# Keys loaded head by head beside the first blocks of queries, and the first tiles of x transposed by TensorE

### What is the reference?

```python
xn = layernorm(x)                                 # x: [8, 2048, 2048] f32, one sequence per core
q, k, v = split(quant(xn) @ wqkv.T)               # 16 query heads, 4 key/value heads of 128
q, k = rope(q), rope(k)
p = softmax(causal(q @ k.T / sqrt(128)))          # a key head serves 4 query heads
s = quant(rmsnorm(p @ v) * norm_w) @ wo.T
g = silu(ffn(xn))                                 # ternary weights, scaled by mean |w|
out = x + s * g
```

### What was edited?

- Tiles 0 to 5 of x are transposed by TensorE (16 transposes into two banks of PSUM) and copied out by ScalarE. Until unit 36 the projection therefore has six banks in place of eight. Tiles 6 to 15 still go by transposing DMA.
- The rotation tables are built after the matmuls of unit 2, in place of ahead of tile 1's quantisation.
- The first two pieces of the gate weights are loaded at unit 29, in place of at the start.
- A key load takes one head. The first range (tiles 0 to 3) is four loads at the same place as before; the second goes beside heads 2, 5, 8, 11 of block 0, the third beside heads 18, 21, 24, 27. The third group of queries is loaded at head 2.
- The first two loads of output weights wait for `pvm` 16, the eighth head of block 0.

```diff
+def unit_bank(i):
+    return i % 6 if i < 36 else i % 8
+PRIOR = {i: max([j for j in range(i) if unit_bank(j) == unit_bank(i)], default=None) for i in range(len(UNITS))}
...
-    start = {3: 4, 5: 5} | {27 + 6 * k: 6 + k for k in range(8)} | {73: 14, 77: 15}
+    start = {4: 4, 6: 5} | {27 + 6 * k: 6 + k for k in range(8)} | {73: 14, 77: 15}
...
+        def load_k(i, g):
+            if g == 0:
+                last = max(n for n, (t, m) in enumerate(UNITS) if t < (4, 8, NT)[i])
+                for j in range(8):
+                    e.wait_ge(s[f"rq_st{j}"].h, stored(last, j) * 16)
             t0, t1 = ((0, 4), (4, 8), (8, NT))[i]
-            dst = at("kTall", KT, NKV * S, BF16).rearrange("p (h n) -> p h n", n=S)[:, :, t0 * 128:t1 * 128]
-            e.dma_start_transpose(dst, qk_d[t0 * 128:t1 * 128, 2048:2560]).then_inc(s[f"kT_in{i}"].h, 16)
+            e.dma_start_transpose(at("kTg", KT + g * 4096, S, BF16)[:, t0 * 128:t1 * 128],
+                                  qk_d[t0 * 128:t1 * 128, 2048 + g * 128:2176 + g * 128]).then_inc(s[f"kT_in{i}"].h, 16)
...
-        load_piece(0)
-        load_piece(1)
...
+                if i == 29:
+                    load_piece(0)
+                    load_piece(1)
                 if i == 87:
                     e.wait_ge(s["mm"].h, UNITS.index((15, 0)) + 1)
                     e.wait_ge(s["xi"].h, NT)
-                    load_k(0)
-                    for k in range(3):
-                        load_q(k)
+                    for g in range(NKV):
+                        load_k(0, g)
+                    load_q(0)
+                    load_q(1)
...
-        load_k(1)
-        load_k(2)
         for item in ATT:
+            if item[0] == "sc" and item[1] in (2, 5, 8, 11):
+                load_k(1, item[1] // 3)
+                if item[1] == 2:
+                    load_q(2)
+            elif item[0] == "sc" and item[1] in (18, 21, 24, 27):
+                load_k(2, (item[1] - 18) // 3)
...
+            if k < 2:
+                e.wait_ge(s["pvm"].h, 16)
...
         for item in QKV:
-            if item[0] == "mm":
+            if item[0] == "X" and item[1] < 6:
+                t = item[1]
+                if t == 0:
+                    e.wait_ge(s["c_ident"].h, 16)
+                e.wait_ge(s["xb"].h, t + 1)
+                for hf in range(2):
+                    if t > 0:
+                        e.wait_ge(s["xev"].h, 2 * t - 1 + hf)
+                    for f in range(8):
+                        mm = e.transpose(banks[6 + hf].ap().bitcast(BF16)[:, f * 128:(f + 1) * 128],
+                                         xb(t)[:, (hf * 8 + f) * 128:(hf * 8 + f + 1) * 128], ident)
+                    mm.then_inc(s["xtm"].h, 1)
+            elif item[0] == "mm":
...
+            elif what == "X" and item[1] < 6:
+                t = item[1]
+                for hf in range(2):
+                    a.wait_ge(s["xtm"].h, 2 * t + hf + 1)
+                    c.done(a.activation(at("xfh", XF + t * 4096 + hf * 2048, 1024, BF16),
+                                        banks[6 + hf].ap().bitcast(BF16), ACT.Copy), s["xev"])
```

More of the change, by code:

```diff
@@ L54 @@
 OLOAD = {(qb, o): max(i for i, (z, n) in enumerate(OLOADS) if n == o and z <= qb) for qb in range(4) for o in range(4)}
+def unit_bank(i):
+    return i % 6 if i < 36 else i % 8
+PRIOR = {i: max([j for j in range(i) if unit_bank(j) == unit_bank(i)], default=None) for i in range(len(UNITS))}
 def qkv_schedule():
-    seq = [("A", 0), ("V", 0), ("B", 0), ("C", 0), ("X", 0), ("mm", 0), ("A", 1), ("V", 1), ("tab",),
+    seq = [("A", 0), ("V", 0), ("B", 0), ("C", 0), ("X", 0), ("mm", 0), ("A", 1), ("V", 1),
            ("B", 1), ("C", 1), ("X", 1), ("mm", 1), ("A", 2), ("V", 2), ("B", 2), ("C", 2), ("X", 2), ("mm", 2),
-           ("A", 3), ("V", 3), ("B", 3), ("C", 3), ("X", 3)]
-    start = {3: 4, 5: 5} | {27 + 6 * k: 6 + k for k in range(8)} | {73: 14, 77: 15}
+           ("tab",), ("A", 3), ("V", 3), ("B", 3), ("C", 3), ("X", 3)]
+    start = {4: 4, 6: 5} | {27 + 6 * k: 6 + k for k in range(8)} | {73: 14, 77: 15}
     k = 0
@@ L394, in psrc, with transposed @@
         return wd_d[p[1] // 2][:, (p[1] % 2) * 1024:(p[1] % 2 + 1) * 1024]
+    def transposed(e, s, t):
+        if t < 6:
+            e.wait_ge(s["xev"].h, 2 * t + 2)
+        else:
+            e.wait_ge(s[f"xT{t % 2}"].h, (t // 2 - 2) * 16)
     def sync_program(e, s):
@@ L449, in sync_program @@
                 load_x(item[1] + 2)
-            elif item[0] == "X":
+            elif item[0] == "X" and item[1] >= 6:
                 t = item[1]
                 e.wait_ge(s["xb"].h, t + 1)
-                if t >= 6:
-                    e.wait_ge(s["mm"].h, max(i for i, u in enumerate(UNITS) if u[0] == t - 6) + 1)
-                    e.wait_ge(s["xf_st"].h, (t - 5) * 16)
+                e.wait_ge(s["mm"].h, max(i for i, u in enumerate(UNITS) if u[0] == t - 6) + 1)
+                e.wait_ge(s["xf_st"].h, (t - 5) * 16)
                 e.dma_start_transpose(at("xft", XF + (t % 6) * 4096, 2048, BF16).rearrange("p (f n) -> p f n", n=128),
@@ L459, in sync_program @@
                 t = item[1]
-                e.wait_ge(s[f"xT{t % 2}"].h, (t // 2 + 1) * 16)
+                transposed(e, s, t)
                 e.dma_start(xf_d[t], at("xft", XF + (t % 6) * 4096, 2048, BF16)).then_inc(s["xf_st"].h, 16)
@@ L638, in gpsimd_program @@
         for k, (qb, o) in enumerate(OLOADS):
-            if k >= 2:
+            if k < 2:
+                e.wait_ge(s["pvm"].h, 16)
+            else:
                 e.wait_ge(s["wom"].h, max(16 * z + 4 * OORDER[z].index(n) for z, n in OLOAD if OLOAD[z, n] == k - 2) + 4)
@@ L701, in tensor_program @@
                 e.wait_ge(s[f"wq_in{m}"].h, 32)
-                e.wait_ge(s[f"xT{t % 2}"].h, (t // 2 + 1) * 16)
-                if i >= 8:
-                    evicted(i - 8)
+                transposed(e, s, t)
+                if PRIOR[i] is not None:
+                    evicted(PRIOR[i])
+                elif i >= 36:
+                    e.wait_ge(s["xev"].h, 12)
                 for f in range(NF):
-                    mm = e.matmul(bank(i % 8), xf(t, f), wq(m, f), start=(f == 0), stop=(f == NF - 1))
+                    mm = e.matmul(bank(unit_bank(i)), xf(t, f), wq(m, f), start=(f == 0), stop=(f == NF - 1))
                 mm.then_inc(s["mm"].h, 1)
@@ L717, in scores @@
                 if h == 0 and qb < 3:
-                    e.wait_ge(s[f"kT_in{qb}"].h, 16)
+                    e.wait_ge(s[f"kT_in{qb}"].h, 64)
                 e.wait_ge(s[f"qh_in{k % 3}"].h, (k // 3 + 1) * 16)
@@ L953, in vector_program @@
                 tables()
-                scale_tables(0)
+                for t in range(3):
+                    scale_tables(t)
             elif what == "B":
@@ L973, in vector_program @@
                 c.done(v.tensor_single_scalar(ax, t1, INV127, ALU.mult))
-                if t > 0:
+                if t > 2:
                     scale_tables(t)
@@ L990, in vector_program @@
                 c.wait()
-                c.done(v.tensor_tensor(t1, bank(i % 8).rearrange("p (h k n) -> p h k n", k=2, n=64),
+                c.done(v.tensor_tensor(t1, bank(unit_bank(i)).rearrange("p (h k n) -> p h k n", k=2, n=64),
                                        bass.AP(ct.tensor, ct.offset, [ct.ap[0], [0, 4], [0, 2], [1, 64]]), ALU.mult))
                 c.done(v.tensor_tensor(t2.rearrange("p (h k n) -> p h k n", k=2, n=64),
-                                       bank(i % 8).rearrange("p (h k n) -> p h k n", k=2, n=64),
+                                       bank(unit_bank(i)).rearrange("p (h k n) -> p h k n", k=2, n=64),
                                        bass.AP(stb.tensor, stb.offset, [stb.ap[0], [0, 4], [0, 2], [1, 64]]),
@@ L1313, in scalar_program @@
                 a.wait_ge(s["spb"].h, t + 1)
-                if t >= 2:
-                    a.wait_ge(s[f"xT{t % 2}"].h, (t // 2) * 16)
+                if 2 <= t < 8:
+                    a.wait_ge(s["xtm"].h, 2 * t - 2)
+                elif t >= 8:
+                    transposed(a, s, t - 2)
                 c.wait()
@@ L1324, in scalar_program @@
                     a.wait_ge(s["vset"].h, 1)
-                    c.done(a.activation(vdst(t), bank(i % 8).rearrange("p (g n) -> p g n", n=128), ACT.Copy,
+                    c.done(a.activation(vdst(t), bank(unit_bank(i)).rearrange("p (g n) -> p g n", n=128), ACT.Copy,
                                         scale=st("c_ax", t)), s["evv"])
```

### What did one profiled run look like?

The page is one execution under the profiler, slowest core; times in us unless marked ns, Lnnn a source line. Parts: engine busy times, 40 slices in busy tenths (PEclk is TensorE's granted clock), DMA queues, the critical chain, the costliest instruction groups (busy, mean ns, idle before and its releaser), DMA issues.

```text
span 3791.9 us, 55452 instructions; the slowest of 8 cores (3762.6 to 3791.9 us)
## 1 busy us (share of the span) xinstructions
PE 3353.6 (88%) x16900; PEld 1578.0 (42%) x16900; DVE 1994.9 (53%) x3087; ACT 1735.8 (46%) x2668; POOL 520.8 (14%) x293
## 2 busy tenths in 40 slices
PE   1899737787784899999999999999999999999999
PEld 0344324444451344444444444444444444444444
DVE  6678435444435766666667777777765121111211
ACT  3156345566762476777666666666652000000000
POOL 1000000000000133333333233333320000000000
PEclk8999868898897999999999999999999999999999
DMA  9569987697778666676656666666647544344441
GB/s 210 135 195 272 208 226 169 181 235 205 198 214 190 212 198 212 198 207 199 207 184 208 204 201 211 204 202 212 200 154 242 144 120 133 109 135 129 104 138 59
DMA packets 485348, 698.44 MB, mean 184 GB/s; under 512 B 265664, under 2 KB 376256, under 8 KB 463424
## 3 DMA queue, kind: packets, MB, share of 16 engines
q1 hardware_dynamic: 449328, 658.72, 58.9%
q0 software_dynamic: 35728, 36.18, 6.6%
HBM read 575.77 MB, written 94.37 MB: 177 GB/s over the span
## 4 chain that ended last, share of the span: by engine, by line
PE 45%; DVE 16%; DMA 16%; ACT 12%; issue 7%; SPq 3%; ACTq 0%; DVEq 0%; POOL 0%; POOLq 0%
PE bank L880 12%; PE quad L880 12%; DMA h<-arena 8%; DVE arena L1150 5%; PE quad L811 5%; PE bank L706 4%; PE quad L706 4%; ACT arena L1284 3%; DMA arena<-wu 3%; PE bank L775 2%; ACT arena L1289 2%; DVE hmx L1143 2%; DMA arena<-woT 2%; DVE arena L1021 2%; PE bank L754 2%
## 5 line engine op out<-in xcount | busy, mean ns | idle before, releaser
L811 PE MATMUL quad<-arena 128*128 128x512 fp8e4 x5120 | 1151.2, 379 | 73.0 <-ACT arena L1380 58.1
L811 PEld LDWEIGHTS quad<-arena 128*128 128x128 bf16 (+1 forms) x5120 | 492.6, 98 | 703.5 <-issue 126.3
L657 POOL TENSOR_TENSOR arena<-arena 128x1024 fp8e4<-128x1024 fp8e4 x240 | 483.5, 2035 | 1054.7 <-DVE arena L1021 582.0
L811 PE MATMUL bank<-arena 128*128 128x512 fp8e4 x2048 | 483.9, 379 | 1.4 <-DVE arena L1200 1.4
L1284 ACT ACTIVATE arena<-arena,wsc 128x1024 int16<-128x1024 f32 x384 | 419.6, 1138 | 82.7 <-DMA arena<-wg 33.8
L880 PE MATMUL bank<-arena 128*128 128x512 fp8e4 x2048 | 444.6, 379 | 0.0
L880 PE MATMUL quad<-arena 128*128 128x512 fp8e4 x2048 | 444.6, 379 | 0.0
L1254 DVE TENSOR_TENSOR arena<-arena 128x512 bf16<-128x512 bf16 x64 | 27.0, 422 | 691.2 <-ACT arena L1438 683.3
L1380 ACT ACTIVATE arena<-quad 128x512 f32<-128x512 f32 x384 | 225.0, 586 | 249.8 <-DVE bank L1225 179.5
L1384 ACT ACTIVATE arena<-quad,c_ag 128x512 bf16<-128x512 f32 x256 | 175.8, 687 | 279.2 <-PE quad L811 174.4
L811 PEld LDWEIGHTS bank<-arena 128*128 128x128 f16 x2048 | 199.9, 98 | 243.8 <-issue 2.3
(11 more groups left out here) (139 smaller groups left out, 3169.3 us busy)
## 6 DMA issues: line engine op xcount, KB each, us to landing
arena<-wd SPq DMA_DIRECT2D x256, 512.0 KB, 5.4
arena<-wg SPq DMA_DIRECT2D x64, 1024.0 KB, 6.6
arena<-wu SPq DMA_DIRECT2D x64, 1024.0 KB, 6.9
arena<-wg SPq DMA_DIRECT2D x128, 512.0 KB, 5.5
arena<-wu SPq DMA_DIRECT2D x128, 512.0 KB, 5.6
h<-arena SPq DMA_DIRECT2D x256, 128.0 KB, 5.6
arena<-h SPq DMA_DIRECT2D x16, 2048.0 KB, 8.4
arena<-woT POOLq DMA_DIRECT2D x20, 1024.0 KB, 26.8
```

The source lines that it names most:

```text
L657: e.tensor_tensor(wb(nb, out, 2 * j, 1024), wb(nb, a, 2 * j, 1024), wb(nb, b, 2 * j, 1024), ALU.subtract, saturate=False).then_inc(s[sem]. ...
L811: mm = e.matmul(bank(dst), xa(p, a, f), wb(nb, b, f), start=(start and f == 0), stop=(f == 7), skip_group_check=not start)
```

### How long did it take before?

| | us |
|---|---|
| median of the runs | 3806.0 |
| lowest run | 3792.07 |
| the profiled execution | 3793.44, span 3791.9 |
| TensorE busy in it | 3353.6 (88%) |
| TensorE busy in 0 to 100 us | 16.4 |
| TensorE busy in 400 to 480 / 480 to 520 / 520 to 560 us | 49.8 / 11.0 / 23.6 |

### What was predicted before the run?

Two stretches of TensorE idling were to shrink, with later stages, bound by TensorE or by pieces per head, passing the shift on: 3793 us less 54 (27 + 27) is about 3739; predicted 3742 us, range 3712 to 3778.

### Did it help?

The kernel now needs 0.51% less time.

The kernel after takes 0.9949 of the time of the kernel before (95% interval 0.993 to 0.9968), some 19 us of 3797. In the profiled executions the slowest core's span goes from 3791.9 to 3770.9 us, and the mean over the eight cores from 3780.2 to 3755.6 us. The profiled execution of after took 3772.45 us. On this machine one die at times runs at a lower clock; such executions are left out of every ratio here.

The account below looks back on a forecast made before the run.

Parts of the forecast that it names:

- the start: Projection's first tiles: with TensorE transposing, the steady run of matmuls begins at about 76 us, 32 earlier; 27 us gained net.
- the hand-over to attention: Between projection and attention: key loads split by heads stop blocking the transfer queue; 27 of 41.8 us gained.
- the 91.6 us of waiting for transposing transfers: Start of the projection: TensorE waits this long for four transposed tiles; with TensorE transposing, no tile queues on a transfer.
- A tile costs 12.94 us: Start: pace per quantised tile; with 13.0 us for the tables, tile 3 is quantised at about 70.5 us.
- I take off 5 us: Start: deduction for matmuls at the low clock and slower supply of tiles 4 and 5, leaving 27 us.
- 27 of 41.8 us: Hand-over: share of TensorE's wait behind ScalarE counted as gained, as some transposes still hold up pieces in blocks 0 and 1.
- the second and third load of keys block the transfer queue: Hand-over: weight pieces wait behind these loads, the last blocking for 30.46 us alone; TensorE loses 41.8 us at once.
- keep away from the first eight heads: Hand-over: the output weights stay clear of these heads of block 0; no separate size given.
- The path to the other side: Blocks 0 and 1: twelve small key transposes block the queue about 5 us each, 60 together; about 3810 us; slower: 0.03.

### Why was the prediction too optimistic: the output weights' 4 MB, and copies in the tiles' chain?

The forecast was 3742 us, from a sum of 54 us (3793 less 54 is 3739): 27 from the start, 27 from the hand-over to attention. The direction was right. The measured ratio is 0.9949, about 19 us; on the mean of the eight cores in the two traces it is 25. (Heads and units are counted from 0; a stretch between two of them is read where VectorE works on them, as the mean of the cores.)

The main cause of the measured outcome: the start carries the gain, and the hand-over wins next to nothing, because 4 MB of output weights, in flight beside the weight pieces that every head waits for, hold the heads back whether the keys are split or not. With the new start alone the kernel took 0.9931 of the time before; with the new hand-over alone 0.9985, an interval that holds 1. With the new start, keys split and the output weights released at the projection's end, as before, it took 0.993: splitting the keys changed nothing that could be measured. In that kernel the stretch from head 2 to head 3 still took 30.4 us, beside 36.0 with whole keys. Releasing the weights after eight heads took 22 us out of that stretch (8.3 us left) and put 21 into the stretch from head 8 to head 11 (38.9 us instead of 17.6). With the release moved to after sixteen heads and nothing else changed, that stretch took 17.3 us, head 15 came 23.6 us earlier and the kernel took 0.9883.

Point by point:

- The start, forecast as 27 us net of a margin of 5, gave 17.0 us at unit 10 of the projection. Its mechanism was right: the 91.6 us of waiting for transposing transfers went, and the chain of tiles took over. Two terms of its sum were mis-sized. "A tile costs 12.94 us" left out that ScalarE now copies the transposed tile between its passes, and waits for TensorE first: tiles 1 and 2 took 15.2 and 14.6 us and tile 3 with the tables 29.0, so tile 3 was quantised at 77.42 instead of 70.5 us, and unit 3's matmuls began at 83.76 instead of 76. With the first two pairs of copies put behind the passes over the next tile, tile 3 was quantised at 71.34 us and unit 10 came 6.4 us earlier. "I take off 5 us" for tiles 4 and 5 and the low clock was short too: on the slowest core the gain shrank from 24.3 us at unit 3's matmuls (108.03 to 83.76) to 16.5 at unit 10. Placing tiles 4 and 5 one unit earlier won back 1.4 us of that; VectorE's share in the rest is not settled.
- The further 4.4 us by the projection's end are not the change's. From unit 10 to the last rotation, cores 0 to 3 took 298.5 to 299.3 us in the profiled execution of before: core 0, its TensorE busy throughout, shows a granted clock of 0.94 to 0.96 of full speed from 240 to 400 us, core 4 one of 1.00. Cores 4 to 7 took 290.1, as did all cores of after and of the kernel with the new hand-over alone, which starts like before. Without these 4.4 the 24.7 us of the mean core are 20, close to the 19 of the ratio.
- The step that failed is the cause of the wait at the hand-over. The prediction put "27 of 41.8 us" down to splitting the keys, since "the second and third load of keys block the transfer queue", and the output weights at nothing once they "keep away from the first eight heads". The wait was there and its size was read rightly: 29.0 us of it on the mean core (39 on core 0) went. But in the kernel before the output weights set off 1.5 us after the first of these key loads, and with them left there splitting the keys was worth 6.8 us from the last rotation to head 15 (107.3 instead of 114.1). The 4 MB do not vanish when they are held back, they fall due eight heads later, in a block that is short of transfers too, and cost 22.9 us more there than the kernel before spent in that stretch. From the last rotation to head 15 it took 114.1 us before, 105.3 after, 104.3 with the new hand-over alone, 107.3 with the weights released at the projection's end, and 81.7 with them after sixteen heads. So the hand-over was worth 8.8 us there instead of 27, and would have been worth 32 with the weights out of the way. How much large key loads would block the queue with no output weights beside them was not run.
- The path to the other side, small key transposes that block the queue for 5 us each, came true for two of the twelve on core 0: one took 5.07 us and one, with later output weights in flight, 13.27. The other ten took 1.2 to 2.2 us each. The time did not rise, and the longest block up to head 15, 17.04 us for a query load, fell to 6.74 for the same load when the output weights came later.
- Between head 15 and head 63 the mean core lost another 4.9 us of the 30.2. It differs by core (core 0 gave back 14.5 us, core 3 gained 8.1), and what makes it was not tried.

That two queues of one core take engine time from one another is shown by the traffic from 462 to 476 us. In the kernel after, the output weights' queue held 56.7% of the 16 engines and SyncE's 59.9%, and SyncE's moved 2.07 MB; with the output weights held back for eight more heads it held 94.6% and moved 3.61 MB. The Trainium skill, page "DMA: Bandwidth & Descriptors", section "Queues, rings and completion order", says that each DMA engine goes round the queues it has work for, a packet at a time. The trace fits that in so far as both queues hold the engines in the same 14 us; the order of single packets was not looked at.

### What carries over to other kernels?

When a wait is put down to one transfer, list what else is in flight in that stretch, and run the kernel with that moved away before changing the transfer: here the wait stayed when the keys were split and went when the output weights moved. Delaying a prefetch by a few items only moves its bill if the stretch it moves to is as short of transfers; put it where its first use still leaves time and the pace is slower, and check the DMA share of that stretch first. When an engine takes over a transfer's job, add its new instructions to that engine's own chain, with the wait that comes ahead of them.

### What did the runs show of the hardware?

A transposing load from DRAM holds the DMA engines out of proportion to its bytes, and far more so beside a second queue. In the kernel before, from 421 to 429 us, three query loads of 0.5 MB had the engines almost to themselves. SyncE's queue (q1) held 98.2% of them and moved 1.31 MB, in packets of 0.25 KB on average:

```profile
q1 hardware_dynamic: 5210, 1.31, 98.2%
arena<-wg SPq DMA_DIRECT2D x1, 1024.0 KB, 6.7
arena<-qk SPq DMA_TRANSPOSE x3, 6.7
```

The last two rows give the time from issue to landing: 6.7 us for a plain load of 1 MB, and 6.7 us for a transposing load of half of that. From 447 to 459 us, while the third key load was under way, SyncE's queue held 68.5% and moved 0.18 MB; the output weights (q0) moved 0.70 MB with 54.0%:

```profile
q1 hardware_dynamic: 734, 0.18, 68.5%
q0 software_dynamic: 320, 0.70, 54.0%
q8 instruction: 1, 0.02, 0.5%
issues: line engine op xcount, KB each, median us to landing
arena<-qk SPq DMA_TRANSPOSE x1, 44.1
```

The last row is the third key load, 1 MB, which landed 44.1 us after its issue. The Trainium skill, page "Advanced Engine Details and Errata", section "X-Bar Transpose (TRN2)", calls such transfers as fast as regular ones; in both stretches the measurement says otherwise.

The time that one transposing load blocks SyncE's queue is no constant of its size. Query loads of the same size took 17.04 us with the output weights in flight and 6.74 us without; with the weights released at the projection's end, an earlier query load took 16.67 us where it took 5.34 in the kernel after.
